# Second feed-forward, first half: routing before the scan's steps, tiles beside the scan, second half behind

**Profile.** One profiled execution on the slowest core, in us unless ns is written; L12 is line 12 of the kernel. 1 busy time (PEld: TensorE's weight loads), 2 busy tenths in 40 slices (PEclk: granted clock), 3 DMA queues, 4 the chain that ended last, 5 costly groups with the idle time before them and its releaser, 6 DMA issues.

```text
span 431.0 us, 9447 instructions
## 1 busy us (share of the span) xinstructions
PE 296.2 (69%) x2552; PEld 241.5 (56%) x2552; DVE 284.4 (66%) x1397; ACT 217.7 (51%) x617; POOL 193.0 (45%) x209
## 2 busy tenths in 40 slices
PE   0723988993977768950485378089997668988840
PEld 0722977982952457720234262058877667977730
DVE  4676683371846996889899988998539683326220
ACT  1741766461877956412650445036645855765620
POOL 2005677777670067532000000067774217778772
PEclk9999999896975999995598558569999979998995
DMA  6941125225110012130000030012124303255310
GB/s 214 419 143 28 48 52 148 53 46 148 43 53 12 3 44 50 40 110 1 0 1 0 2 97 1 0 39 56 54 52 137 105 10 108 75 170 151 73 42 0
DMA packets 27904, 30.46 MB, mean 71 GB/s; under 512 B 4414, under 2 KB 23104, under 8 KB 27600
## 3 DMA queue, kind: packets, MB, share of 16 engines
q1 hardware_dynamic: 21600, 16.74, 12.0%
q0 software_dynamic: 6256, 13.12, 11.7%
HBM read 17.98 MB, written 12.32 MB: 70 GB/s over the span
## 4 chain that ended last, share of the span: by engine, by line
PE 35%; DVE 31%; ACT 9%; issue 9%; POOL 8%; DMA 6%; DVEq 1%; ACTq 0%; POOLq 0%; SPq 0%
PE y_ps L603 12%; DVE state L1215 6%; DVE step_pf L1211 5%; PE h_ps L589 4%; POOL y_rows L446 3%; PE h_ps L591 3%; PE h_ps L590 3%; PE h_ps L523 3%; DMA xs<-x_rows,from_row 3%; DMA step_pf<-last_rows,from_row 3%; ACT xn L705 2%; PE shared L651 2%; POOL out L440 2%; DVE stats L880 2%; DVE x L1124 2%
## 5 line engine op out<-in xcount | busy, mean ns | idle before, releaser
L758 ACT ACTIVATE hT<-h_ps,b 128x128 f32<-128x128 f32 x368 | 104.9, 368 | 54.3 <-PE h_ps L591 53.0
L430 POOL DMA_INDIRECT xs<-x_rows,from_row x69 | 67.6, 980 | 137.6 <-DVE from_row L1053 117.2
L603 PE MATMUL y_ps<-w,hT 128*128 x736 | 108.2, 292 | 8.7 <-DVE xs L1115 4.2
L603 PEld LDWEIGHTS y_ps<-w,hT 128*128 128x128 f32 x736 | 93.3, 199 | 14.2 <-issue 11.5
L446 POOL DMA_INDIRECT y_rows<-xs,to_row x69 | 69.8, 1011 | 62.6 <-DVE xs L1115 44.2
L589 PE MATMUL h_ps<-xT,w 128*128 128x128 f16 x368 | 74.4, 229 | 8.1 <-ACT xT L748 7.0
L591 PE MATMUL h_ps<-xT,w 128*128 128x128 f16 x368 | 74.3, 229 | 0.0
L590 PE MATMUL h_ps<-xT,w 128*128 128x128 f16 x368 | 73.8, 228 | 0.0
L748 ACT ACTIVATE xT<-xT_ps 128x256 f16<-128x256 f16 x92 | 35.7, 391 | 39.4 <-PE xT_ps L576 39.0
L505 PE MATMUL shared<-ident,xn 128*128 128x128 f32 x96 | 22.2, 379 | 46.1 <-ACT xn L705 46.1
L1215 DVE TENSOR_REDUCE state<-step_pf 128x16 f32<-128x48 f32 x256 | 51.1, 199 | 3.8
(11 more groups left out here) (122 smaller groups left out, 462.7 us busy)
## 6 DMA issues: line engine op xcount, KB each, us to landing
x_rows<-xhl SPq DMA_DIRECT2D x12, 256.0 KB, 3.1
xhl<-y_rows SPq DMA_DIRECT2D x12, 256.0 KB, 3.4
x<-x_in SPq DMA_DIRECT2D x8, 256.0 KB, 7.7
step_pf<-w_in SPq DMA_DIRECT2D x1, 2048.0 KB, 10.1
w<-w_in SPq DMA_DIRECT2D x1, 2048.0 KB, 15.4
xs<-x_rows,from_row POOLq DMA_INDIRECT x69, 3.4
y_rows<-xs,to_row POOLq DMA_INDIRECT x69, 2.3
last_rows<-x SPq DMA_DIRECT2D x4, 256.0 KB, 2.9
```

Of the source, the lines that this page charges most:

```text
L430: pool.indirect_dma_start(out=to[:, i, :], out_offset=None, in_=rows, in_offset=bass.IndirectOffsetOnAxis(ap=from_row[p][:, i:i + 1], axis ...
L603: ins = pe.matmul(y_ps[i % 2][:, 0:D], hT[i % 2][:, c * P:(c + 1) * P], flat[:, bass.ds(e * F + c * D, D)], start=(c == 0), stop=(c == FC ...
L758: act.activation(hT[i % 2][:, c * P:(c + 1) * P], h_ps[i % 2][:, c * P:(c + 1) * P], ACT.Gelu, bias=b1[:, bass.ds(e * FC + c, 1)], scale=1 ...
```

**Old kernel.**

| | before |
|---|---|
| time, median of 3 runs | 435.87 us (433.67 to 436.14) |
| span of the profiled execution | 431.0 us |
| PE, PEld busy | 296.2, 241.5 us |
| DVE busy | 284.4 us |
| ACT busy | 217.7 us |
| POOL busy | 193.0 us |
| chain that ended last | PE 35%, DVE 31%, ACT 9%, issue 9%, POOL 8%, DMA 6% |

**Task.**

```python
x = L0_attn_u                                          # [16, 256, 128]
x = x + 0.5 * ffn(layernorm(x), W1, b1, W2, b2, Wr, br)
x = x + attn(layernorm(x), ...)
x = x + 0.5 * ffn(layernorm(x), W1, b1, W2, b2, Wr, br)

# attn: a linear recurrence over the 256 steps (state [16, 128]), then two products
    z_new = d_t * (S_t * z - DT * A_t * S_t * y)
    y_new = d_t * (DT * S_t * z + S_t * y)
    x_new = concatenate([z_new, y_new], axis=-1) + F_t
    y = einsum('btn,dn->btd', xs, C) + einsum('bte,de->btd', u, D_mat)

# ffn: top-1 of 8 experts
    logits = x @ Wr + br
    idx, gates = argmax(logits), the softmax at idx
    for ei in range(8):
        h = gelu(xf @ W1[ei] + b1[ei]);  y = h @ W2[ei] + b2[ei]
        out = out + y * (gf * (idxf == ei))[:, None]
```

**Modification.** In `ORDER` the routing of pass 2 (logits, gate, rank) comes before the second block of projections; `outputs(1, 0)` and `(1, 1)` stand between tiles of pass 2 rather than before them; the last six tiles of pass 2 stand ahead of the normalisation of pass 3, instead of being spread over its routing. On VectorE the coefficient slices of steps 32 to 64 move behind the norm, `low` and `choose` of pass 2; `low`, `choose`, `place`, `index` and `gates` take one scan instruction for two of theirs instead of one for one; the slices of steps 64 to 128 follow with the first four copies of pass 2 among them; sixteen copies, instead of twelve, stand before the end of the scan; the other seven run beside the norm of pass 3 from its 40th instruction. On GpSimd the gathers of pass 3 follow the last scatter of pass 2. The combine of pass 2 stands before all results of pass 3 on VectorE.

```diff
-LOGITS_AT = 18
-LAST_BEFORE = 16
...
-    ("logits", 2), ("proj", 1, 1), ("gate", 2), ("outputs", 1, 0), ("rank", 2), ("inverse", 2), ("outputs", 1, 1),
-    ("tiles", 2, 0, 6), ("outputs", 1, 2), ("tiles", 2, 6, 13), ("outputs", 1, 3), ("outputs", 1, 4), ("post", 1),
-    ("tiles", 2, 13, 17), ("norm", 3, 0), ("tiles", 2, 17, LOGITS_AT), ("norm", 3, 1), ("norm", 3, 2),
-    ("norm", 3, 3), ("logits", 3),
-    ("gate", 3), ("rank", 3), ("tiles", 2, LOGITS_AT, 20), ("inverse", 3), ("tiles", 2, 20, 22), ("slot_gates",),
-    ("tiles", 2, 22, NS), ("tiles", 3, 0, NS),
+    ("logits", 2), ("gate", 2), ("rank", 2), ("proj", 1, 1), ("inverse", 2),
+    ("tiles", 2, 0, 1), ("outputs", 1, 0), ("tiles", 2, 1, 5), ("outputs", 1, 1),
+    ("tiles", 2, 5, 12), ("outputs", 1, 2), ("tiles", 2, 12, 17), ("outputs", 1, 3),
+    ("outputs", 1, 4), ("post", 1),
+    ("tiles", 2, 17, NS), ("norm", 3, 0), ("norm", 3, 1), ("norm", 3, 2), ("norm", 3, 3), ("logits", 3),
+    ("gate", 3), ("rank", 3), ("inverse", 3), ("slot_gates",), ("tiles", 3, 0, NS),
...
-LOGITS_IN = {0: 0, 2: NS % 2, 3: LOGITS_AT % 2}
+LOGITS_IN = {0: 0, 2: NS % 2, 3: NS % 2}
...
             for i in there_and_back(2, 2 * AHEAD):
-                if i == LAST_BEFORE:
-                    gathers(3, range(2 * AHEAD))
+                pass
+            gathers(3, range(2 * AHEAD))
...
-            run_beside(slices(1, 32, 64, coefficients, matrices), steps_1, 1)
             run_beside(norm(2), steps_1, 1, 2)
-            run_beside(chain(low(2), choose(2)), steps_1, 1)
-            advance(steps_1, 4)
-            run_beside(chain(slices(1, 64, 96, coefficients, matrices), place(2), index(2), gates(2),
-                             slices(1, 96, TH, coefficients, matrices)), steps_1, 1)
-            advance(steps_1, 10)
-            run_beside(copies(2, 0, 5), steps_1, 6)
-            advance(steps_1, 6)
-            run_beside(copies(2, 5, 12), steps_1, 6)
+            run_beside(low(2), steps_1, 1, 2)
+            run_beside(choose(2), steps_1, 1, 2)
+            run_beside(chain(slices(1, 32, 64, coefficients, matrices), place(2), index(2), gates(2)), steps_1, 1, 2)
+            run_beside(both(slices(1, 64, TH, coefficients, matrices), copies(2, 0, 4), 9), steps_1, 1)
+            run_beside(copies(2, 4, 16), steps_1, 8)
...
             run(steps_1)
-            advance(norm_3, 28)
-            run_beside(copies(2, 12, 15), norm_3, 9)
-            run(norm_3, copies(2, 15, 16), low_3, copies(2, 16, 17), choose(3))
+            advance(norm_3, 40)
+            run_beside(copies(2, 16, NS), norm_3, 6)
+            run(norm_3, low_3, choose(3))
             run(place_3, index(3), gates(3))
 
-            run_beside(copies(2, 17, 21), slot_gates(), 4)
-            run(slot_sums(), copies(2, 21, NS), results(0, 12))
+            run(slot_gates(), slot_sums())
             for g in range(G4):
                 run(combine(2, g, out_ready))
-            run(results(12, NS))
+            run(results(0, NS))
```

**After the run.** Slower: a run takes 4.2% more time than it did.

The changed kernel takes 452.63 us (median of 4 runs, 450.77 to 455.59) against 435.76 us (433.67 to 436.14): ratio 1.0418, 95% interval 1.0363 to 1.0472, slower. The span of the profiled execution is 450.4 us, 19.4 us more than before; the medians of the timed runs differ by less, 16.9 us. Lines shift by two in the changed kernel (the scan's pair is L1209 and L1213, the copy L1113).

A forecast was written before the change was run, and what follows sets the result against it. Bounds: VectorE's program order to the second scan's end, then pass 3's routing, then GpSimd's 52 transfers. Terms +16 +7 -1.5 -8 = +13.5 us, taken as 11 for overlapping waits: 447 us, range 438 to 456.

The forecast's parts named there:

- Earlier routing of pass 2: Routing of pass 2 ends some 9 us earlier, 281.3 to about 272 us, with fewer scan steps and slices in it.
- The wait at the first copy: VectorE stands 12 us from about 277 us, as outputs(1, 0) delays pass 2's first product to about 289 us.
- The waits behind outputs(1,1) and (1,2): Copies wait behind these chunks, which need steps 64 and 96 made just before: some 2 and 5 us more.
- Post(1) 16 us later: At the scan's end, added waits less those of before, with four more copies, move post(1) from 321.3 to about 337 us.
- the four waits that it named: VectorE's waits: first copy 12 us, outputs(1, 1) and (1, 2) 2 and 5 us, norm of pass 2 some 5 us.
- the waits of before: Waits in the kernel before, about 9 us, subtracted from the new waits in the post(1) term.
- overlap of waits: Some waits may overlap, so the sum of +13.5 us was taken as 11 us.
- Six tiles ahead of the last norm, +7: From post(1) to ScalarE's normalisation, about 18.5 us instead of 11.7, as copies begin after forty norm instructions: +7 us.
- The routing behind it, -1.5: Routing behind the normalisation of pass 3 is freer of tiles: 1.5 us less.
- Six transfers fewer on GpSimd, -8: Six leftover scatters of pass 2 leave GpSimd's 52 back-to-back transfers, 1.33 us each: about 8 us off.
- the forecast's sum of +13.5 us: Whole kernel: post(1) +16, normalisation of pass 3 +7, routing behind it -1.5, GpSimd transfers -8 us.
- The other side: First copies find tiles ready, scan ends where it did, six transfers fewer: 431 us; faster by over 1% had chance 0.11.

The follow-up runs named there:

- second half of the change alone: Kernel before up to its 12 copies and post(1), with the changed kernel's new order behind it: 438.89 us, ratio to the kernel before 1.01.
- The first half alone: Changed kernel up to post(1), with the order of the kernel before behind it: 455.09 us, ratio to the kernel before 1.0458.

**Why the prediction was right in direction and range, and where its sum was off.**

The forecast was slower, 447 us, range 438 to 456. Measured were 452.6 us (435.8 before), so the kernel lost 16.9 us where 11 were forecast. The stages below are read from the two profiled executions, whose spans differ by 19.4 us.

**The main cause.** VectorE runs the scan and the tile copies in one program order. The change puts output chunks of the scan ahead of tiles on TensorE at places where a copy then comes due on VectorE: the copies of tiles 0, 4 and 11 waited 9.2, 3.3 and 6.7 us, 19.1 us in all against 6.0 before, and the scan waited with them. It took 114.9 us instead of 88.9, with six more copies inside it. With the chunks alone placed elsewhere (outputs(1,0), the scan's steps up to 32, in TensorE's rest ahead of the tiles, the other two one and two tiles later) the waits fell to 8.7 us and the ratio to the kernel before from 1.042 to 1.019. Two of the three waits were mutual: the routing, with one scan instruction for two of its own, leaves steps 64 and 96 so late that TensorE rested 2.9 us for each, and then VectorE waited for TensorE. One scan instruction for one in `place`, `index` and `gates` alone removed both rests and brought the ratio to 1.018. The forecast had that these two chunks need steps made just ahead of the copies; it had neither the thin scan in the routing as the reason, nor what the rests do to TensorE's clock. With both edits the ratio was 1.012 and no more: TensorE was busy for 39.65 of the 42 us ahead of outputs(1,3), the chunk up to step 120, with seventeen tiles and two chunks to do, where the kernel before had thirteen tiles and one chunk, and ran the other chunk while it had nothing else to do.

**Earlier routing of pass 2: half of it came.** Forecast were row indices 9 us earlier, at about 272 us; the first gather left at 277.2 us instead of 281.7, 4.5 us earlier (6.3 us, counted from the scan's start). The norm was moved to the front of the scan, but it began at nearly the same time (232.4 us, before 232.8): it needs TensorE's transposes behind the first scan's last output chunk, and VectorE stood 4.7 us for them, where the kernel before made coefficient slices in that time. The changed kernel's VectorE:

```profile
232.39 0.48 DVE L1224 TENSOR_TENSOR x<-x,shared 128x128 f32<-128x128 f32 x2 [4.70 <-PE shared L663]
```

The forecast had that wait, at 5 us, but not that it takes back most of what moving the slices away had given.

**The wait at the first copy: mechanism right, size a little high.** Forecast 12 us, measured 9.2 us. The chunk outputs(1,0) stands between the first tile's hidden layer and its way back as the forecast read it: it ran at 283.3 to 288.6 us, and the first product came at 290.4 us (forecast 289). VectorE came to the copy at 281.3 us and not at 277, since the routing had not ended as early as forecast. TensorE in the changed kernel:

```profile
283.31 1.98 PE L646 MATMUL shared<-uT,d_w 128*128 128x512 f32 x2
285.12 3.61 PE L649 MATMUL shared<-state,out_w 128*128 128x256 f32 x8
...
289.25 1.11 PE L601 MATMUL y_ps<-w,hT 128*128 x8
```

**The waits behind outputs(1,1) and (1,2): forecast 2 and 5 us, measured 3.3 and 6.7.** TensorE's clock made them longer: in the 4 us from 320 us, behind a stretch in which it was busy for 1.09 of 4 us, the granted clock was 0.50, the level of 1.2 GHz. The changed kernel by windows of 4 us (the stretch, its length and TensorE's busy time in us, instructions, granted clock, DMA share, GB/s):

```profile
312.00:316.00 4.00, 4.00 (x56) 1.00 0.24 53
316.00:320.00 4.00, 1.09 (x12) 0.91 0.24 49
320.00:324.00 4.00, 4.00 (x7) 0.50 0.30 45
```

The kernel before kept 1.00 through its chunk at 299 to 304 us. A rest of 2.9 us thus cost about a microsecond more than itself: the first two matmuls of the chunk took 2.07 us behind the rest, and 1.08 us in the kernel with one scan instruction for one, where there was none. Shorter rests went either way: behind 1.85 us (both edits at once) the clock was 0.57 in the 4 us from 296 us, and behind 1.72 us (the chunks alone moved) the same two matmuls took 1.08 us. The Trainium skill, "TensorE: Matmul & The Clock Gate", section "HAM oscillation — how this bites in real kernels", describes batches of matmuls between waits for a DMA that each start at the lower clock. The trace shows such a start too, though behind a single wait for VectorE (0.50 behind the rest, 1.00 in the window from 312 us before it).

**Post(1) 16 us later: the term that was mis-sized most.** Post(1), the addition of the scan's outputs to x, came 23.2 us later. 1.8 us of that is drift ahead of the scan. The waits are not what was missed: VectorE's idle time from the scan's start to post(1) rose by 15.3 us (29.9 against 14.5), and the forecast's waits came to 15 (12, 2, 5 and 5, less 9 of before). That this fits so well is in part luck: the four waits that it named measured 23.8 us against its 24, but 6.1 us of others stood beside them, and the waits of before were 14.5 us and not 9. The largest thing missed was not in the sum at all: the scan's own instructions took 4.3 us more. Between two independent instructions one added 0.10 us (13.3 us for 137), behind another scan instruction 0.24 us (28.3 us for 119), and the change left 32 more of the second kind. The forecast had no term for that. The last 1.8 us hold the four more copies ahead of post(1), for which the forecast's 16 us leave 1 us. It also gave 2.5 us back for overlap of waits, and none shows in these sums.

**Six tiles ahead of the last norm, +7: measured +4.6.** From post(1) to ScalarE's normalisation it was 15.7 us instead of 11.1; two products stood ready when the copies began. **The routing behind it, -1.5: measured +0.4.** **Six transfers fewer on GpSimd, -8: measured -8.7.** Against the forecast's sum of +13.5 us the profiled executions thus show +19.4: 7.2 us more up to post(1), about 1 us less behind it. This second half of the change alone, on the old first half, made the kernel 1% slower: what GpSimd saves (8.7 us) is less than the 12.3 us by which the first gather of pass 3 comes later there. The first half alone made it 4.6% slower.

**The other side did not occur.** The strongest way to a faster kernel was that the first copies find their tiles ready. They did not, and even with both edits, the waits at copies down from 19.1 to 9.3 us, the kernel stayed 1.2% slower.

**What to carry to other kernels.**

Where one engine runs a long dependent chain and also drains another engine's results, every wait of a drain is a wait of the chain: before moving drains forward, write down for each one which item of the other engine's order stands ahead of its producer, and for each such item which step of the chain it needs in turn. Put the consumers of the chain's steps where the other engine rests anyway, and thread the chain through other instructions at a rate that makes each step before its consumer comes up; but work moved ahead of the chain's end has to fit the other engine's free time there, or it is only moved. Two mends that each give back 10 us may be largely the same 10 us: here both together gave back 13.

**What the runs showed of the hardware that was not expected.**

The dependent pair of the scan costs VectorE 0.24 us for each instruction when run back to back and 0.10 us when independent instructions stand between (the records overlap there: one begins about 0.1 us before the other ends):

```profile
307.05 0.21 DVE L1213 TENSOR_REDUCE state<-step_pf 128x16 f32<-128x48 f32 x1
307.29 0.19 DVE L1209 TENSOR_TENSOR step_pf<-step_m,state 128x32 f32<-128x32 f32 x1
307.52 0.21 DVE L1213 TENSOR_REDUCE state<-step_pf 128x16 f32<-128x48 f32 x1
```

```profile
243.64 0.48 DVE L878 BATCH_NORM_STATS2 stats<-x 128x6 f32<-128x128 f32 x2
244.04 0.19 DVE L1213 TENSOR_REDUCE state<-step_pf 128x16 f32<-128x48 f32 x1
244.14 0.48 DVE L878 BATCH_NORM_STATS2 stats<-x 128x6 f32<-128x128 f32 x2
```

The first three rows are of the scan by itself, the second three of the scan beside the norm, both in the changed kernel: start to start 0.23 us, against 0.10 us from the scan instruction to the next one.
